# A two-layer adapter kernel: the split of B half a group later, w0 and x first on their queues

## What was changed

On the queues: the load of the first group of x moves from the head of ScalarE's queue to the second place of SyncE's, so that w0 is the first on ScalarE's. In the splits: ScalarE makes the high part of B for chunk (g, 1) in chunk (g, 0), and for (g+1, 0) in (g, 1), where it made (g+1, c) in (g, c). VectorE makes the low part of (g, 1) behind `hidden` of (g, 0) instead of ahead of it, and of (g+1, 0) behind `hidden` and `rank_in_place` of (g, 1), instead of at the head of that chunk.

```diff
         def _(sp):
             sp.dma_start(idx_i[:], idx.partition_broadcast(1)).then_inc(idx_in, 16)
+            load_x(sp, 0)
             load_w(sp, 0, Wg, 0, slice(0, 1))
...
         def _(act):
-            load_x(act, 0)
             act.dma_start(w0_rep[:], w0).then_inc(w0_in, 16)
...
             rank_in_hi(2)
-            b_up_hi(2, 1)
 
             for j in range(4, J):
...
                     x1T_out(n)
-                if g + 1 < G:
-                    b_up_hi(g + 1, c)
+                if c == 0:
+                    b_up_hi(g, 1)
+                elif g + 1 < G:
+                    b_up_hi(g + 1, 0)
                 if (c == 0 and g >= 3) or j == 5:
                     ad_hi(g)
...
                 if c == 0:
-                    b_up_lo(g, 1)
                     if g + 1 < G:
                         diagonal(g + 1, adapters(g + 1))
-                else:
-                    if g + 1 < G:
-                        b_up_lo(g + 1, 0)
-                    if g >= 3:
-                        ad_lo(g)
-                        bd_lo(g)
+                elif g >= 3:
+                    ad_lo(g)
+                    bd_lo(g)
...
                 hidden(j)
+                if c == 0:
+                    b_up_lo(g, 1)
                 if n is not None:
                     rank_in_place(n)
+                    b_up_lo(n, 0)
                     rank_in_lo(n)
```

## The program it belongs to

```python
x = x + einsum('bct,bcd->bdt', x, w0[idx])
gate = x @ Wg + (x @ Ag[idx]) @ Bg[idx]      # 256 -> 1024, rank 16
up   = x @ Wu + (x @ Au[idx]) @ Bu[idx]
h    = silu(gate) * up
out  = x + h @ Wd + (h @ Ad[idx]) @ Bd[idx]  # 1024 -> 256
```

## Baseline

| What | Value |
|---|---|
| time, median of 3 runs | 137.29 us (136.59 to 137.47) |
| profiled execution, own time | 132.31 us |
| its span | 130.5 us |
| granted TensorE clock, mean | 0.997 |
| TensorE (PE) busy | 116.4 us, 89% of the span |
| VectorE (DVE) busy | 76.0 us, 58% |
| ScalarE (ACT) busy | 62.8 us, 48% |
| GpSimd (POOL) busy | 23.3 us, 18% |
| bytes moved by DMA | 15.73 MB |

### Profiler output for the unedited kernel

How to read it: one execution, slowest core, us unless ns; L and a number is a source line. 1 busy time by engine, 2 the same in 40 slices (tenths; PEclk the granted TensorE clock), 3 DMA queues, 4 the chain that set the end, 5 groups by cost and what they waited for, 6 DMA issues and landing times.

```text
span 130.5 us, 2229 instructions
## 1 busy us (share of the span) xinstructions
PE 116.4 (89%) x650; PEld 102.1 (78%) x650; DVE 76.0 (58%) x164; ACT 62.8 (48%) x122; POOL 23.3 (18%) x72
## 2 busy tenths in 40 slices
PE   6699898699399999999359999999999999999991
PEld 6588776388288989698158888888888888888990
DVE  2284898992986634960478745865575647434311
ACT  1465768825673337700782646273628271523220
POOL 2026001993093000050060031003000000000000
PEclk9999999999999999999999999999999999999998
DMA  3896989656536000038138108300850100010001
GB/s 90 276 358 192 330 262 383 221 181 202 170 121 234 6 3 5 0 105 261 36 82 254 71 0 251 150 0 5 246 159 0 40 0 0 5 43 0 0 20 60
DMA packets 6909, 15.73 MB, mean 121 GB/s; under 512 B 1138, under 2 KB 3570, under 8 KB 6130
## 3 DMA queue, kind: packets, MB, share of 16 engines
q1 hardware_dynamic: 6322, 14.82, 35.7%
q10 hardware_dynamic: 576, 0.79, 1.8%
HBM read 14.55 MB, written 1.05 MB: 120 GB/s over the span
## 4 chain that ended last, share of the span: by engine, by line
PE 73%; DVE 13%; DMA 7%; issue 2%; ACT 2%; SPq 1%; ACTq 0%; DVEq 0%
PE y_ps L618 6%; PE y_ps L619 6%; PE y_ps L620 6%; PE hT_ps L590 5%; PE gate_ps L548 5%; PE gate_ps L554 5%; PE up_ps L563 5%; PE gate_ps L563 5%; PE up_ps L548 5%; PE up_ps L554 5%; DVE b_lo L777 4%; DMA w_rep<-in_w 3%; DMA b_raw<-in_B_all 3%; PE side_ps L521 3%; PE gate_ps L576 2%; PE hT_ps L532 2%
## 5 line engine op out<-in xcount | busy, mean ns | idle before, releaser
L777 DVE TENSOR_TENSOR b_lo<-b_raw,b_hi 128x1024 fp32r<-128x1024 f32 x16 | 19.6, 1224 | 6.8 <-ACT b_hi L393 6.7
L393 ACT ACTIVATE b_hi<-b_raw 128x1024 fp32r<-128x1024 f32 x16 | 17.0, 1065 | 11.8 <-DMA b_raw<-in_B_all 11.7
L338 POOL COPY ad_grp<-ad_raw 128x128 f32 x32 | 12.7, 439 | 55.3 <-DVE wdx L782 44.7
L793 DVE TENSOR_TENSOR hT_lo<-hT_ps,hT_hi 128x512 fp32r<-128x512 f32 x16 | 11.0, 690 | 16.0 <-ACT hT_hi L423 16.0
L618 PE MATMUL y_ps<-wdx,hT_hi 128*128 128x320 f32 x60 | 19.6, 327 | 0.0
L620 PE MATMUL y_ps<-wdx,hT_lo 128*128 128x320 f32 x60 | 18.6, 309 | 0.0
L619 PE MATMUL y_ps<-wdx,hT_hi 128*128 128x320 f32 x60 | 18.6, 309 | 0.0
L417 ACT ACTIVATE sg<-gate_ps 128x512 f32<-128x512 f32 x16 | 9.5, 595 | 18.0 <-PE gate_ps L579 18.0
L801 DVE TENSOR_TENSOR h<-up_ps,sg 128x512 f32<-128x512 f32 x16 | 11.0, 689 | 6.1 <-PE up_ps L579 3.4
L423 ACT ACTIVATE hT_hi<-hT_ps 128x512 fp32r<-128x512 f32 x16 | 9.5, 594 | 8.9 <-PE hT_ps L590 8.9
L327 POOL COPY a_grp<-a_raw 128x64 f32 x32 | 10.1, 407 | 11.3 <-DMA a_raw<-in_A_in 7.3
(11 more groups left out here) (83 smaller groups left out, 204.5 us busy)
## 6 DMA issues: line engine op xcount, KB each, us to landing
b_raw<-in_B_all SPq DMA_DIRECT2D x24, 288.0 KB, 3.6
b_raw<-in_B_all SPq DMA_DIRECT2D x16, 128.0 KB, 4.3
wd_raw<-in_Wd SPq DMA_DIRECT2D x2, 512.0 KB, 5.9
out_dram<-out_sb SPq DMA_DIRECT2D x8, 128.0 KB, 2.9
w_raw<-in_Wu SPq DMA_DIRECT2D x2, 256.0 KB, 6.0
w_raw<-in_Wg SPq DMA_DIRECT2D x1, 512.0 KB, 5.2
w_raw<-in_Wu SPq DMA_DIRECT2D x1, 512.0 KB, 5.9
ad_raw<-in_A_down SPq DMA_DIRECT2D x1, 512.0 KB, 6.7
```

Of the source, the lines that this page charges most:

```text
L338: last = pool.tensor_copy(ad_grp[:, g % 2, :, s, :], ad_raw[:, bass.ds(ns[s], 1)].rearrange("p a t r -> p (a t) r"))
L393: act.activation(b_hi[:, g % 2, :, cols], b_part(b_raw[:, g % 2], c), ACT.Copy).then_inc(b_hi_ready, 1)
L777: dve.tensor_tensor(b_lo[:, g % 2, :, cols], b_part(b_raw[:, g % 2], c), b_hi[:, g % 2, :, cols].bitcast(F32), ALU.subtract).then_inc(b_lo ...
L793: dve.tensor_tensor(hT_lo[:, j % 2], hT_by_tile, hT_hi[:, j % 2].bitcast(F32), ALU.subtract).then_inc(hT_lo_ready, 1)
```

## Expected

It took the kernel as bound by the order in which TensorE gets its operands; -3.7 (wait) + 0.5 (low half) - 0.5 (start) = -3.7 us gave 133.7 us, range 132.3 to 136.0.

## Measured

Change in run time: -3.0%.

| | before | with the change |
|---|---|---|
| time, median of 10 runs each | 136.62 us (134.85 to 137.47) | 132.15 us (130.53 to 132.94) |
| ratio, 95% interval | | 0.970 (0.963 to 0.977) |
| span of the profiled execution | 130.5 us | 130.8 us |
| its granted TensorE clock, mean | 0.997 | 0.972 |

The kernel became 4.5 us faster, yet the two profiled spans are alike. The last line of the table says why they can't be compared as wholes: the profiled execution of before ran at a clock that none of its 20 other executions with a known clock reached (0.950 to 0.987). The ratio compares only the runs within 1.5% of each kernel's fastest and the medians take all runs, so the two need not give the same quotient. Each stretch of the two traces has to be compared with its clock beside it.

A forecast was written before the change was run, and what follows sets the result against it.

The forecast's parts named there:

- The wait would go, 3.7 us: Ahead of group 4's rank-in product: splitting B's first half one chunk later removes nearly all of TensorE's 3.7 us wait.
- The later low half would cost 0.5 us behind group 3, and nothing in later groups: VectorE's low half (1.22 us) delays the low part of xa by about 0.5 us; from group 4 some 0.6 us slack.
- The start would give 0.5 us: At the start: w0 issued 0.4 us earlier; one transfer less ahead of the second Wg tile may give 0.5 us.
- The sum: Whole kernel: -3.7 + 0.5 - 0.5 = -3.7 us, giving 133.7 us.
- The rival: Gather still holds TensorE 3.7 us, at the ranks; low half adds 0.5 us in six groups: 140.3 us; 0.04 slower by over 1%.
- The term of the clock: TensorE's granted clock over the span: stays at nine tenths or more; no time was forecast for it.

## Looking back

### Why the prediction was right, and which of its terms was not

Main cause: one wait of TensorE is gone. Before, ScalarE and VectorE split the first half of B for group 4 in chunk (3,0) and at the head of chunk (3,1), but the gather of that half landed only at 62.7 us. All that stood behind it in VectorE's list was late, and TensorE idled 3.7 us ahead of the rank-in product of group 4 (x times A). From the gate product of chunk (3,0) to that of chunk (4,0) it took 17.83 us before and 14.38 with the change. The kernel became 4.5 us faster in the medians (136.62 to 132.15 us, ratio 0.970, 0.963 to 0.977); about 3.7 us of that is this wait. The prediction said 133.7 us (132.3 to 136.0) for a kernel then measured at 137.29 us; in the comparison that gave 132.15 us, before itself measured 136.62, and the ratio of 0.970 puts 137.29 at 133.2. With that one half moved alone the kernel took 129.39 us, against 136.63 for before; with a third buffer, which brings the gather earlier and moves no split, 128.80. Either has a ratio of about 0.95, and in both traces the wait is gone.

Point by point:

- **The wait would go, 3.7 us.** Right. At equal granted clock the whole change gives this size or a little more: seven runs with it at 0.972 to 0.974 average 132.2 us, six runs of before at 0.972 to 0.975 average 135.9 (these are from the later comparisons). At 0.959 to 0.963 it is 132.9 us (two runs) against 136.9 (twelve), at 0.986 to 0.987 130.3 (three) against 134.6 (one).
- **The later low half would cost 0.5 us behind group 3, and nothing in later groups.** Right. The wait of the gate's rank product in chunk (3,0) grew from 0.32 to 0.79 us, and the waits of TensorE show none in later groups.
- **The start would give 0.5 us.** This step failed: no run shows the gain, and the traces point to a loss. With the loads alone the kernel took 137.48 us against 136.63, a ratio of 1.002 (0.995 to 1.009). The first token mix did start earlier, at 5.06 us for 6.63. But ScalarE copies its product behind the splits of both halves of the first Wg tile. The prediction looked at the second half alone, which came at 7.66 us, and did not see that x, put ahead of the first half on SyncE's queue, makes that one the late half: it is split from 7.79 us for 5.27, and now both splits stand behind the late half. The first gate product slipped from 8.62 to 9.27 us. This slip did not last: the second token mix began at 10.79 us, for 10.87 before. What lasted is that SyncE's later issues slipped by some 0.5 us. In the change's trace the chain up to the first residual product runs through them: A_down landed at 23.4 us for 22.2, and that product began at 27.18 us for 26.39. In the traces at full clock up to 24 us it began at 26.4 to 26.6 us with the loads of before and at 26.8 and 27.2 with those of the change.
- **The sum.** At full clock the traces give less than forecast. The change with TensorE kept busy at the start ran at a clock of 1.000 in its profiled execution, and its span was 127.8 us against 130.5 before at 0.997: 2.7 us, not 3.7. The missing 1.0 us is the start term (0.5 us forecast as gain, some 0.7 us lost up to chunk (3,0), by the chain of waits, 0.4 of it ahead of the first residual product) less a restart 0.2 us better than the wait alone. This is one trace against one; the timed runs at equal lower clocks gave 3.7 to 4.3 us, and why they give more is not shown. In the medians the granted clock came on top, a term that the prediction did not have (0.972 for 0.962). That the time came out so near the forecast is in part luck: one term was missed in sign as far as the traces tell, and another was not seen.
- **The rival**, that the gather would hold TensorE at the rank products instead (140.3 us), did not come about: TensorE reached the rank products of chunk (4,0) without a wait.

The term of the clock: the prediction took it as full from the profile, which said 0.997. But the 20 other executions of before lie at 0.950 to 0.987, with a median of 0.962, and those of the change have a median of 0.972. Half-clock stretches (the 1.2 GHz level) follow idle time of TensorE in the traces: in the change's own, the down products go from 0.31 to 0.47 us each shortly behind an idle time of 2.5 us, and again behind the next one of 2.4. The Trainium skill says in "TensorE: Matmul & The Clock Gate" (Part 1) that idleness lets the clock fall to 1.2 GHz and that at its start the same kernel can run cold for a varying number of products. These runs vary in the same way in mid-kernel, since the idle time of 2.4 us ahead of group 1's residual product was followed by half clock in three traces (the change, the loads alone, and before with products in the wait) and not in the other five. The two kernels with the single wait removed and the loads left alone ran at 0.987 to 1.000 and gained 7.2 and 7.8 us, twice the wait. The runs point to the loads for the change's lower clock, as they opened an idle time of 3.0 us at the start: with the splits alone it took 130.27 us at 0.987 to 0.998, with the loads kept but TensorE fed useless products there 130.24 at 0.987 to 1.000. By what way this idle time acts is not shown, since the half-clock stretches of the change's trace begin only at 28 us.

What stays open: why the mean clock rises with the wait gone. Products that filled the wait itself kept the clock full behind it, yet three of four runs stayed at 0.96, with the half-clock stretches in other places, and the time did not move (136.17 us against 135.75). So the clock's share of the gain is measured only roughly, and how it hangs on this wait is not shown.

### What to carry to other kernels

An operation that waits for a transfer belongs in an in-order engine's list at the place where its result is due, not where it could run at best: all that stands behind it inherits the transfer's lateness. If a buffer is to be had, an earlier transfer does the same, here at 128.80 us instead of 136.63 with nothing moved. Before a profile is used as a budget, look at its granted clock beside those of the other executions, and before a load is moved ahead on a queue, at what then stands behind it.

### What the runs showed of the hardware

- One kernel's executions mostly differ by 1.2% to 1.3% of clock at a time (0.987, 0.974, 0.962, 0.950), and a step of that size was worth some 0.7 to 1.9 us: the change averaged 130.3 us at 0.986 to 0.987, 132.2 at 0.972 to 0.974 and 132.9 at 0.960.
- An idle time of TensorE can cost its own length and then more: with the loads alone, the stretch behind an idle time of 3.97 us ran partly at half clock and took 6.68 us; behind 3.69 us of idle, the same work took 4.29 us at full clock before.
- Of two transfers of 256 KB on two queues, the one with one more transfer ahead of it took 5.4 to 6.4 us from issue to landing, the other 3.8 to 4.5, in all eight traces.
